# Moving the first attention slots in among the token tiles of a fused early-fusion transformer layer

### What is the reference?

```python
h = einsum('bhid,oi,od->bho', x, weighted_sum, weight)        # x: (8, 512, 256, 4)
h = concatenate([h, txt], axis=1)                             # (8, 640, 256)
h = h + attn(layernorm(h))                                    # 16 heads of 64, softmax over 640 keys
h = h + ffn(layernorm(h))                                     # 768 hidden, quantised, scales over the whole tensor
```

### What does the change do?

- Front: the token tiles' PSUM copies rotate through four banks (two after tile 18). Transposes of `X` go two tiles at a time. Q, K, V and maxima of slots 0 and 1 stand between the last tiles and the turns of batches 2 to 6.
- The first layernorm's statistics stay on VectorE, the normalising itself goes to ScalarE (scale and bias per row).
- Batch 7's layernorm, transposes and split move into slots 0 to 4, through the `small` bank.
- ScalarE waits for the first x tile before it issues the weights' loads. The FFN weight turns alternate with token tiles.
- In every slot the scaling of the joined maxima (`to_unit`) moves from VectorE to ScalarE, and the joining becomes a reduce.
- The batch's O and L pieces and its second layernorm stand up to a slot later. Four of the five first-half O tiles of the last batch are accumulated in the last output instead.

On VectorE:

```diff
             def maximum(S, i):
...
-            def to_unit(S):
+            def join_halves(S):
                 dve.wait_ge(top_free, n_top(S, 9) + 1)
-                v.tensor_tensor(nmax_all[:, :], nmax[:, 0, :], nmax[:, 1, :], ALU.min).then_inc(nmax_joined, 1)
-                dve.wait_ge(nmax_joined, S + 1)
                 if S:
-                    dve.wait_ge(proj_full, n_proj["row", S - 1] + 1)
-                dst = nm_cols[:, :, :].rearrange("p t (h c) -> p t h c", h=2)[:, :, :, 0]
-                v.tensor_scalar(dst, nmax_all[:, :].rearrange("p (t h) -> p t h", h=2), 1.0 / M_UNIT, None, ALU.mult).then_inc(nm_ready, 1)
+                    dve.wait_ge(nm_ready, S)
+                v.tensor_reduce(nmax_all[:, :], nmax[:, S % 2, :, :], op=ALU.min, axis=AX.X).then_inc(nmax_joined, 1)
```

On ScalarE:

```diff
+            def to_unit(S):
+                act.wait_ge(nmax_joined, S + 1)
+                if S:
+                    act.wait_ge(proj_full, n_proj["row", S - 1] + 1)
+                dst = nm_cols[:, :, :].rearrange("p t (h c) -> p t h c", h=2)[:, :, :, 0]
+                fn(dst, nmax_all[:, :].rearrange("p (t h) -> p t h", h=2), ACT.Copy, scale=1.0 / M_UNIT).then_inc(nm_ready, 1)
...
                 for p in range(5):
                     N = 10 * S + 2 * p
                     exponentials(N)
                     if p == 1 and S:
                         save_half(2 * S - 1)
+                    if p == 4 and S + 1 < SLOTS:
+                        to_unit(S + 1)
                     if p == 4:
                         save_half(2 * S)
...
+            def normalise1(b):
+                act.wait_ge(row_ready, b + 1)
+                for j in range(TT):
+                    fn((xn2 if b == LATE else xn)[:, j, :], h_all[:, b * TT + j, :], ACT.Identity,
+                       bias=rs_1[b % 2][:, 4, j:j + 1], scale=rs_1[b % 2][:, 0, j:j + 1]).then_inc(xn_ready, 1)
...
+            act.wait_ge(x_loaded[0], 16)
             for i, w in enumerate((wq, wk, wv)):
                 act.dma_start(w_raw[i][:, :].rearrange("p (k n) -> p k n", k=KT), w.rearrange("(k p) n -> p k n", p=128)).then_inc(attn_w_loaded, 16)
```

On TensorE:

```diff
-            for S in range(2):
-                for wi in range(2):
-                    project(wi, S, 0)
-                    project(wi, S, 1)
-                    if 2 * S + wi < 3:
-                        small_fill(("V", 0, 2 * S + wi))
-                for i in range((10, 2)[S]):
-                    top_tile(S, i)
...
+            for n in range(6):
+                tok(3 + n // 4, n % 4)
+                turn_ffn(n)
+            pe.wait_ge(ffn_lo_ready, 12)
+
+            tok(4, 2)
+            turn_x(0, 0)
+            turn_x(0, 1)
+            tok(4, 3)
+            turn_x(0, 2)
...
+            tok(6, 2)
+            turn_x(4, 0)
+            turn_x(4, 1, 1)
+            project(0, 1, 0)
+            project(0, 1, 1)
+            tok(6, 3)
+            turn_x(4, 2)
+            top_tile(0, 0)
+            pe.wait_ge(x_lo_ready, 3 * 4 + 2)
+            small_fill(("V", 0, 1))
+            top_tile(0, 1)
...
+            tok(7, 3)
+            top_tile(0, 8)
+            turn_x(6, 2)
+            top_tile(0, 9)
+            top_tile(1, 0)
             pe.wait_ge(unit_ready, 3)
             max_row(0)
+            top_tile(1, 1)
+            pe.wait_ge(h_copied, 4 * B)
+            pe.wait_ge(x_lo_ready, 3 * LATE)
             for S in range(SLOTS):
                 pe_slot(S)
```

More of the change, by code:

```diff
@@ L112, in build @@
         rs = place("rs", [128, 4, TT], F32)
-        nmax = place("nmax", [128, 2, 2 * TT], F32)
+        bn6_1 = [place(f"bn6_1{i}", [128, TT, 6], F32) for i in range(2)]
+        bn2_1 = [place(f"bn2_1{i}", [128, TT, 2], F32) for i in range(2)]
+        rs_1 = [place(f"rs_1{i}", [128, 5, TT], F32) for i in range(2)]
+        nmax = place("nmax", [128, 2, 2 * TT, 2], F32)
         nmax_all = place("nmax_all", [128, 2 * TT], F32)
@@ L156, in build @@
         QH, QL, KH, KL = ([place(f"{n}{i}", [128, T], F16, a) for i in range(SETS)] for n in ("QH", "QL", "KH", "KL"))
-        nm_row = [place(f"nm_row{i}", [128, T], F16, a) for i in range(2)]
         v_part = [place(f"v_part{i}", [128, TT, 256], F32, a) for i in range(2)]
         assert a[0] <= h_at
+        a = [ab_at]
         probs = place("probs", [128, RING, 2, HT], F32, a)
@@ L169, in build @@
         h2 = place("h2", [128, TT, D], F32, a)
+        assert a[0] == h_at + B * TT * D * 4
         xn2 = place("xn2", [128, TT, D], F32, a)
+        nm_row = [place(f"nm_row{i}", [128, T], F16, a) for i in range(2)]
         a = [stage_at]
@@ L260, in small_use @@
                 use = ("sum", S - 1)
+            elif b == 0 and (s, p) in LATE_X:
+                use = ("X", LATE, LATE_X.index((s, p)))
             elif p == 2 or (p == 4 and s % 2 == 0):
@@ L339, in _ @@
                 spread(S)
-                if s == 4 and b:
+                if S == 4:
+                    sp.wait_ge(late_stored, 16)
+                    load_h(0)
+                if s == 5 and b:
                     store_h(b - 1)
@@ L402, in delta_low @@
                 pool.tensor_tensor(KL[S % SETS][:, 128:T], dk[:, :], dk_hi[S % 2][:, :], ALU.subtract).then_inc(dk_lo_ready, 1)
+            for b in range(4):
+                store_tokens(b)
             delta(0)
             delta_low(0)
+            for b in range(4, LATE):
+                store_tokens(b)
+            pool.wait_ge(h_stored, 16 * LATE)
             for S in range(SLOTS):
+                if S == 2:
+                    store_tokens(LATE)
                 for u in range(10):
@@ L447, in tok @@
             def tok(b, i):
+                m = 4 * b + i
+                bank = m % (4 if m < WIDE else 2)
                 pe.wait_ge(x_loaded[i], 16 * (b + 1))
-                pe.wait_ge(h_copied, 4 * b + i + 1)
+                if m >= WIDE:
+                    pe.wait_ge(h_copied, m - 1)
+                elif m >= 4:
+                    pe.wait_ge(h_copied, m - 3)
                 for n in range(KT * DC):
                     k, d = divmod(n, DC)
-                    last = mm(ps[:, i, 0:D], xbuf[i][:, k, d, :], w2[:, k, d, :], start=n == 0, stop=n == KT * DC - 1)
+                    last = mm(ps[:, bank, 0:D], xbuf[i][:, k, d, :], w2[:, k, d, :], start=n == 0, stop=n == KT * DC - 1)
@@ L453, in tok @@
                 last.then_inc(tok_done, 1)
[L455 to L469, removed]
-                pe.wait_ge(ffn_deq, w + 1)
[L471 to L493, removed]
+            def turn_x(b, part, v_uses=0):
+                bank, tiles = ((6, (0, 1)), (7, (2, 3)), (6, (4,)))[part]
+                if part == 1:
+                    pe.wait_ge(small_free, v_uses)
+                if b or part == 2:
+                    pe.wait_ge(x_lo_ready, 3 * b + (0, -1, 1)[part])
+                pe.wait_ge(xn_ready, TT * b + tiles[-1] + 1)
+                for k in range(KT):
+                    for n, i in enumerate(tiles):
+                        at_c = (k * len(tiles) + n) * 128
+                        last = nc.tensor.transpose(ps[:, bank, at_c:at_c + 128], xn[:, i, k * 128:(k + 1) * 128], ident[:, :])
+                last.then_inc(xt_done, 1)
@@ new lines, in turn_ffn @@
+            def turn_ffn(n):
+                w, g = divmod(n, 2)
+                bank = 4 + 2 * (n % 2)
+                pe.wait_ge(ffn_deq, w + 1)
+                if n >= 2:
+                    pe.wait_ge(ffn_lo_ready, 2 * (n - 1))
+                for m in range(6):
+                    if w < 2:
+                        src = ffn_raw[w][:, m * D + g * 128:m * D + (g + 1) * 128]
+                        dst = ps[:, bank + m // 3, (m % 3) * 128:(m % 3 + 1) * 128]
+                    else:
+                        dt_, f = divmod(m, 3)
+                        src = ffn_raw[w][:, dt_ * F + (3 * g + f) * 128:dt_ * F + (3 * g + f + 1) * 128]
+                        dst = ps[:, bank + dt_, f * 128:(f + 1) * 128]
+                    last = nc.tensor.transpose(dst, src, ident[:, :])
+                last.then_inc(ffn_t_done, 1)
@@ new lines, in _ @@
+            for b in range(3):
+                for i in range(4):
+                    tok(b, i)
+            pe.wait_ge(ident_ready, 2)
+            for n in range(6):
[7 more added lines that the diff above has]
+            turn_x(0, 2)
+            tok(5, 0)
+            turn_x(1, 0)
+            turn_x(1, 1)
+            tok(5, 1)
@@ new lines, in _ @@
+            turn_x(1, 2)
+            pe.wait_ge(w_lo_ready, 4)
+            tok(5, 2)
+            turn_x(2, 0)
+            turn_x(2, 1)
+            project(0, 0, 0)
+            project(0, 0, 1)
+            tok(5, 3)
+            turn_x(2, 2)
+            tok(6, 0)
+            turn_x(3, 0)
+            turn_x(3, 1)
+            project(1, 0, 0)
+            project(1, 0, 1)
+            tok(6, 1)
+            turn_x(3, 2)
+            pe.wait_ge(x_lo_ready, 3 * 3 + 2)
+            small_fill(("V", 0, 0))
@@ new lines, in _ @@
+            tok(6, 2)
```

(194 more changed lines are left out.)

206 lines of the change are left out of this document (109 added, 97 removed).

### What did one profiled run look like?

How to read it: one execution, slowest core, us unless ns; L and a number is a source line. 1 busy time by engine, 2 the same in 40 slices (tenths; PEclk the granted TensorE clock), 3 DMA queues, 4 the chain that set the end, 5 groups by cost and what they waited for, 6 DMA issues and landing times.

```text
span 2037.5 us, 40068 instructions
## 1 busy us (share of the span) xinstructions
PE 1777.5 (87%) x14812; PEld 1025.6 (50%) x14812; DVE 1505.5 (74%) x2123; ACT 1117.6 (55%) x1696; POOL 1010.6 (50%) x717
## 2 busy tenths in 40 slices
PE   6885999998998999899899989999998879882069
PEld 5773444554554455455445545544554457551058
DVE  5684577778778777877877787787678566698986
ACT  1222666656665665565565656556655624797810
POOL 0041666666666666666566666666666700131000
PEclk9897999999999999999999999999999989997579
DMA  8341000000100100010010001001000100234633
GB/s 294 115 166 39 8 20 15 14 15 23 37 14 15 46 14 14 15 46 15 14 43 17 15 14 43 18 14 40 19 16 14 45 15 0 84 150 148 214 105 124
DMA packets 68491, 105.78 MB, mean 52 GB/s; under 512 B 11248, under 2 KB 51824, under 8 KB 68336
## 3 DMA queue, kind: packets, MB, share of 16 engines
q1 hardware_dynamic: 56224, 85.43, 13.2%
q10 hardware_dynamic: 10704, 12.99, 1.8%
q0 software_dynamic: 1408, 5.24, 0.7%
HBM read 51.52 MB, written 31.46 MB: 41 GB/s over the span
## 4 chain that ended last, share of the span: by engine, by line
PE 60%; issue 15%; DVE 10%; ACT 9%; POOL 4%; SPq 0%; ACTq 0%; DMA 0%; DVEq 0%; POOLq 0%
PE ps L550 14%; PE ps L564 13%; PE ps L506 10%; PE ps L593 5%; ACT probs L777 4%; PE ps L584 4%; PE ps L709 4%; PE ps L527 4%; POOL psum_p L423 3%; PE ps L452 2%; DVE nmax L1075 2%; PE ps L575 2%; ACT gq L892 2%; ACT ubuf L874 1%; DVE inv L1089 1%
## 5 line engine op out<-in xcount | busy, mean ns | idle before, releaser
L777 ACT ACTIVATE probs<-ps,sc 128x640 f32<-128x640 f32 x640 | 508.7, 795 | 543.0 <-PE ps L550 542.7
L423 POOL TENSOR_TENSOR psum_p<-psum_p,probs 128x640 f32<-128x640 f32 x384 | 594.8, 1549 | 267.8 <-ACT probs L777 253.0
L1075 DVE TENSOR_REDUCE nmax<-ps 128x2 f32<-128x640 f32 x640 | 522.0, 816 | 193.7 <-PE ps L527 185.5
L564 PE MATMUL ps<-probs,v_part 128*64 128x320 f32 x2560 | 421.4, 451 | 0.0
L423 POOL TENSOR_TENSOR psum_p<-probs 128x640 f32<-128x640 f32 x128 | 197.2, 1541 | 227.7 <-ACT probs L777 227.7
L564 PEld LDWEIGHTS ps<-probs,v_part 128*64 128x64 f32 x2560 | 156.8, 137 | 164.6 <-issue 82.6
L527 PE MATMUL ps<-KH,QH 64*128 64x320 f16 x1280 | 195.8, 302 | 50.2 <-DVE nmax L1075 49.2
L550 PE MATMUL ps<-QH,KL 64*128 64x320 f16 x1280 | 193.0, 298 | 0.0
L550 PE MATMUL ps<-QH,dk_hi 64*128 64x320 f16 x1024 | 159.7, 308 | 18.2 <-ACT probs L777 13.8
L550 PEld LDWEIGHTS ps<-QH,dk_hi 64*128 64x128 f16 x1024 | 49.8, 93 | 221.7 <-ACT probs L777 111.5
L550 PE MATMUL ps<-QL,dk_hi 64*128 64x320 f16 x1024 | 154.7, 298 | 0.0
(11 more groups left out here) (197 smaller groups left out, 3453.9 us busy)
## 6 DMA issues: line engine op xcount, KB each, us to landing
inv_all<-inv SPq DMA_DIRECT2D x504, 40.0 KB, 1.9
xbuf<-x_t SPq DMA_DIRECT2D x32, 512.0 KB, 3.3
u_scratch<-ubuf SPq DMA_DIRECT2D x48, 320.0 KB, 2.2
uin<-u_scratch SPq DMA_DIRECT2D x30, 512.0 KB, 3.4
h_scratch<-h_all POOLq DMA_DIRECT2D x8, 640.0 KB, 3.9
h<-h_scratch SPq DMA_DIRECT2D x8, 640.0 KB, 4.4
h_scratch<-h SPq DMA_DIRECT2D x8, 640.0 KB, 3.5
hin<-h_scratch SPq DMA_DIRECT2D x10, 512.0 KB, 4.9
```

The costliest lines, as they stand in the source:

```text
L423: pool.tensor_tensor(dst, src, probs[:, N % RING, :, :], ALU.add).then_inc(sum_done, 1)
L564: last = mm(av[64 * h:64 * h + 64, :], v_part[S // 2 % 2][:, j, c:c + 64], probs[:, N % RING, h, :], start=j == 0, stop=j == TT - 1)
L777: fn(probs[:, N % RING, :, :], score, ACT.Exp, scale=S_SCORE).then_inc(prob_ready, 1)
L1075: v.tensor_reduce(nmax[:, half, 2 * t:2 * t + 2], peak, op=ALU.max, axis=AX.X, negate=True).then_inc(top_free, 1)
```

### What were the times without the change?

| | before |
|---|---|
| median of 3 runs | 2039.08 us (2036.23 to 2040.27) |
| the profiled execution | 2039.17 us, span 2037.5 us |
| busy share of PE, DVE, ACT, POOL | 87%, 74%, 55%, 50% |
| the chain that ended last, PE / issue / DVE / ACT / POOL | 60% / 15% / 10% / 9% / 4% |

### What happened to the run time?

The edit saved 1.3% of the run time.

The changed kernel takes 2012.09 us (2011.91 to 2013.08, 4 runs) against 2037.65 us for the kernel before in the same comparison: a ratio of 0.987, 95% interval 0.9845 to 0.9894. The profiled execution took 2011.91 us, its span is 2010.1 us; before it was 2037.5 us.

What follows compares the result with a forecast made beforehand. The prediction took TensorE to bound the front only until the last token tile, with serial work on the path after it. It summed 2039 - 33 (front) - 4 (slots) = 2002 us, range 1986 to 2018.

Steps and rivals of the forecast that it cites:

- The main cause: Front, last token tile to first scores: 42 us of serial work on the path, hidden between tiles; about 27 us go.
- that term: Front stretch of 42 us: TensorE's own share stays, 15 us at the full clock, so about 27 us go.
- x ahead of the weights: Start of the front: the first token tile should start some 3 us before 12.94 us.
- slots that start at the full clock: First slots: full clock instead of the 0.74 of 200 to 220 us, worth about 3 us.
- The gain from alternating the weight turns with tiles: Front: saves a few us, set against new TensorE waits for the first batch's statistics and for maxima.
- a gain of 4 us: Slots: cheaper joining of maxima, scaling on ScalarE behind the exponential; little expected, 4 us over 64 slots.
- The strongest way to slower: Most slots: row matmuls wait for exponential plus scaling, scores slip 1 us each, 64 us; 2070 us, slower chance 0.04.

### Why was the prediction right, and where its terms were off?

**The main cause was named and is shown.** Before, 42.4 us lay between the last token tile and the first scores, in which Q, K, V and maxima of two slots and the last batch's layernorm were made one after another. Put among the tiles or into later slots, they leave 4.0 us there and the tiles end 11.9 us later, so the first scores start 26.5 us earlier; the kernel is 25.6 us faster (2012.09 against 2037.65 us). With only Q, K, V and the maxima of the first slots put back behind the tiles, the first scores start 16.1 us later and the kernel takes 2033.45 us, 0.9964 of the kernel before. With only the last batch's layernorm put back in front of the slots, they start 9.6 us later and the kernel takes 2021.26 us, 0.9908 of the kernel before. 16.1 + 9.6 = 25.7 of the 26.5 us, if the two add; both together were not put back. By the end of the second layernorm the first part is still worth 18.8 us, the second only 1.4 us; 6.8 of the 9 us between the whole times of the kernel with that layernorm in front and the changed one stand in a stretch of the FFN that neither touches (85.1 against 78.3 us).

**The estimate of that term was good.** The prediction took 15 us for TensorE's own share of the stretch at the full clock and 27 us as the rest. Of the 42.4 us before, TensorE stood idle for 20.3 us. Q, K, V, the maxima and the first row matmuls, from the start of each to the start of the next and without waits, took it 19.6 us there, and take it 15.4 us in the changed kernel, at a higher granted clock. 26.5 us went.

**Six microseconds more of the front did not come.** The prediction added 3 us for x ahead of the weights and 3 us for slots that start at the full clock.
- The first tile does start 4.3 us earlier (8.61 against 12.94 us), but the fifth needs a PSUM bank that ScalarE must copy out, and ScalarE was still issuing loads until 32.5 us (29.7 before). So the fifth tile waits 10.10 us and starts 2.6 us later. Behind that wait the granted clock is 0.58 from 34.3 to 40 us, where it was 1.00 before. Without ScalarE's wait for x, the fifth tile starts 1.8 us earlier. The term had the wrong sign.
- The clock did hold at 1.00 from 180 to 220 us, and slot 0 took 19.98 us instead of 21.73; but slots 1 and 2 lost more than that. Nor is the 1.8 us of slot 0 the front's for certain: the kernel before with only the scaling on ScalarE took 19.46 us for it.
- The gain from alternating the weight turns with tiles, which the prediction set against new waits, did come and was used up: 19 tiles were done at 94.8 us where it had been 18, and yet, with the first slots' work put back behind them, the last tile ends at 160.62 us against 160.76 before.

The Trainium skill, "DMA: Bandwidth & Descriptors", section "Issuing engines are not separate DMA queues", says that loads issued by different engines run on the same 16 DMA engines and interleave, and that the time to issue one is usually small beside the transfer itself. In this trace that holds for ScalarE's first four loads (0.45 to 0.49 us of the 6.9 to 16.1 us to their landing), but not for the next: its issue of the first FFN weight took 7.01 of the 20.1 us to its landing, and ScalarE's first copy stood behind all its issues.

**The step that was missing: what the moved batch costs in the slots.** The prediction gave the slots a gain of 4 us and no loss. They lost 7.3 us up to slot 8, 6.7 of it in slot 2, and won 7.2 us from slot 8 to slot 56. Slot 2 took 27.75 us against 21.03. There GpSimd adds the bias to the late batch and stores it ahead of the key differences that ScalarE waits for, ScalarE takes its work in order, the late batch's copy stands behind, and TensorE's next top tile waits 3.72 us. With the store behind the differences the slot took 23.13 us; with the late batch's layernorm in front and the store left where it is, 23.50 us. So either half alone leaves 2.1 to 2.5 us of the 6.7; together they make the long wait. The batch moved out of the front thus bought 9.6 us and left 1.4 us by the end of the second layernorm.

**The gain within the slots came from another part than I gave it to.** I put it down to the joining of maxima and their scaling behind the exponential. The kernel before with that part alone won nothing from slot 8 to slot 56 (0.5 us in 1086). The six kernels in which the output and second layernorm pieces are shifted took 1077.1 to 1081.2 us there, the two without the shift 1085.7 and 1086.2 us. What is left of the change in those slots is that shift; it was not tried alone, so this is by elimination.

**So part of the agreement is luck.** The forecast gain was 37 us, 33 in the front and 4 in the slots. The front gave 26.5 us, and the slots nothing on balance, since a loss of 7.3 us that was not forecast and a gain of 7.2 us that came from another part than forecast cancelled. The range was wide enough for this.

**Which part makes room.** With the first layernorm's normalising put back on VectorE, in the order statistics first, the kernel takes 2042.68 us, 1.0003 of the kernel before: TensorE waits for the normalised rows 24.7 us in seven batches. In the run with the first slots' work behind the tiles the normalising is on ScalarE, and yet the last tile ends no earlier than before. So among the tiles the move to ScalarE, with all else that changed there, bought no time that shows; in this order of work it is the condition under which the other matmuls fit among the tiles.

The strongest way to slower, that in every slot the row matmuls and scores slip by 1 us behind ScalarE's scaling, did not come about: the row matmuls' waits for the scaled maxima add up to 14.3 us over 64 slots, against 11.9 us for VectorE's scaling before.

### What carries over to other kernels?

As an estimate of what hiding serial set-up between two well-filled stages is worth, take its length less the bottleneck engine's own share at the full clock; here 42.4 less 15.4 is 27.0 us, and 26.5 came. Work that is moved into a full stage is paid for where engines that take their work in order meet: price each place it goes to, by what stands behind it on ScalarE and GpSimd. Loads that start the first matmul earlier did not help here, because the engine that empties its banks was still issuing loads.

### What did the runs show of the hardware?

VectorE's busy time holds waiting. In the changed kernel it was busy 18.4 and 18.6 of 20 us from 100 to 140 us, which I read as full. The timelines of VectorE and of GpSimd there:

```profile
107.86 2.85 DVE L1175 TENSOR_SCALAR rs<-bn 128x5 f32<-128x5 f32 x1
110.74 0.17 DVE L1176 TENSOR_SCALAR rs<-rs 128x5 uint32<-128x5 uint32 x1
```

```profile
107.78 2.89 POOL L403 TENSOR_TENSOR h_all<-h_all,bo_row 128x1280 f32<-128x1280 f32 x1 [4.57 <-ACT xn L825]
```

An operation on 5 elements for each partition takes 2.85 us beside GpSimd's 2.89 us addition, and ends with it; the same operation a batch earlier (98.15 us), beside none, took 0.17 us. In slot 2 the same addition stretches an operation of VectorE over 640 elements (the low part of the attention output) to 3.04 us; with the addition moved behind GpSimd's key differences it took 1.42 us, and the addition, which then came second, 3.48 us. The Trainium skill, "SBUF — State Buffer", section "Who interferes with whom", says that VectorE and GpSimd share one pair of ports as an exclusive lock, and that, of two instructions that need it, the one that comes second is blocked until the first is through. The durations here agree. With the normalising on VectorE the same stretch shows 11.8 and 12.2 us busy, with 47 and 53 instructions against 55 and 67: in the batch looked at, its short operations took 0.17 us each, and none fell beside the addition.

Issuing loads can hold an engine for long: in the changed kernel, from 7.80 to 32.5 us ScalarE did nothing else, with single issues of 7.01 us (a 768 KB weight) and 4.17 us, while the first four, of 1 MB each, took 0.45 to 0.49 us. And the stretch of the FFN that reads an intermediate back from memory took from 78.3 to 87.6 us in profiles of kernels that do not differ there; why is not shown.
